# An LSTM loop: who copies the state out of PSUM, and who makes the masked inputs

**Trace summary.** How to read it: one execution, slowest core, us unless ns; L and a number is a source line. 1 busy time by engine, 2 the same in 40 slices (tenths; PEclk the granted TensorE clock), 3 DMA queues, 4 the chain that set the end, 5 groups by cost and what they waited for, 6 DMA issues and landing times. The chain is left out here.

```text
span 2532.6 us, 51612 instructions
## 1 busy us (share of the span) xinstructions
PE 2196.1 (87%) x21892; PEld 1468.5 (58%) x21892; DVE 1339.5 (53%) x2386; ACT 899.4 (36%) x1837; POOL 457.3 (18%) x332
## 2 busy tenths in 40 slices
PE   6628759999699999758689999899999999999994
PEld 1213327888333333535467777777777777777774
DVE  7769664443655555365345454444544455454553
ACT  0035022332244444206244444344443444444441
POOL 0020131121122222022212122121211212112110
PEclk9969879999599999879689999999999999999996
DMA  9700032220200000000300100000000000100000
GB/s 391 325 8 0 20 97 69 69 70 3 87 1 0 0 0 0 15 26 1 130 1 3 51 1 20 35 20 35 1 20 35 20 34 1 53 1 1 1 1 9
DMA packets 16382, 104.93 MB, mean 41 GB/s; under 512 B 2628, under 2 KB 3652, under 8 KB 8512
## 3 DMA queue, kind: packets, MB, share of 16 engines
q1 hardware_dynamic: 16200, 102.23, 10.8%
HBM read 84.90 MB, written 0.52 MB: 34 GB/s over the span
## 5 line engine op out<-in xcount | busy, mean ns | idle before, releaser
L2548 PE MATMUL gh_psH<-gh_w,gh_zT 128*128 128x256 f32 x2048 | 519.2, 387 | 3.2 <-DVE gh_zT L2487 2.4
L2548 PEld LDWEIGHTS gh_psH<-gh_w,gh_zT 128*128 128x128 f32 x2048 | 360.3, 191 | 89.2 <-issue 54.2
L2381 POOL TENSOR_TENSOR gh_p<-gh_p,gh_tot 128x1600 f32<-128x1600 f32 x64 | 183.2, 2863 | 963.1 <-DVE gh_tot L2479 963.1
L2435 ACT ACTIVATE gh_pT<-gh_psR 100x512 f32<-100x512 f32 x256 | 146.8, 596 | 400.3 <-PE gh_psR L2607 400.1
L2477 DVE TENSOR_REDUCE gh_tot<-gh_p 128x16 f32<-128x1600 f32 x64 | 116.5, 1820 | 292.1 <-ACT gh_p L2442 292.1
L2565 PE MATMUL gh_psR<-g_xT,gh_qkv 128*128 128x128 f32 x2048 | 250.7, 282 | 17.2 <-issue 12.3
L2565 PEld LDWEIGHTS gh_psR<-g_xT,gh_qkv 128*128 128x128 f32 x2048 | 248.8, 196 | 22.4 <-issue 15.1
L2428 ACT ACTIVATE gh_qT<-gh_psR 128x512 f32<-128x512 f32 x256 | 152.7, 597 | 106.2 <-PE gh_psR L2565 106.2
L2467 DVE TENSOR_REDUCE gh_top<-gh_psS 128x16 f32<-128x1600 f32 x64 | 116.7, 1824 | 118.8 <-PE gh_psS L2589 118.8
L2607 PE MATMUL gh_psR<-ident,gh_p 128*100 128x128 f32 x1024 | 146.2, 275 | 8.5 <-ACT gh_v L2417 8.5
L1507 PE MATMUL lstm_psG<-lstm_w,lstm_hT 128*32 128x512 f32 x1024 | 135.7, 594 | 0.6 <-DVE lstm_hT L1438 0.6
(11 more groups left out here) (491 smaller groups left out, 3592.6 us busy)
## 6 DMA issues: line engine op xcount, KB each, us to landing
gene_ring<-in_genes SPq DMA_DIRECT2D x39, 1120.0 KB, 12.0
gh_w<-in_g_w SPq DMA_DIRECT2D x8, 2048.0 KB, 8.1
delta_y_rolled<-delta_y SPq DMA_DIRECT2D x32, 448.0 KB
gh_qkv<-in_g_qkv SPq DMA_DIRECT2D x8, 1161.0 KB, 5.1
lstm_w<-in_lstm SPq DMA_DIRECT2D x1, 4608.0 KB, 14.4
g_pre<-in_g_pre SPq DMA_DIRECT2D x1, 1600.0 KB, 6.7
delta_w<-in_delta SPq DMA_DIRECT2D x1, 1408.0 KB, 7.1
switch_w<-in_switch SPq DMA_DIRECT2D x1, 1240.0 KB, 5.8
```

Source lines behind the costliest of these rows:

```text
L2381: nc.gpsimd.tensor_tensor(PR[:, b, :, :, :], PR[:, b, :, :, :], tot[:, b, :, :].unsqueeze(3).broadcast_to([P, SPANS, 4, LATENT]), ALU.mult ...
L2435: rounds(t, k, SPANS, lambda r, bank: a(PT[:, r, :, :].rearrange("p a b -> p (a b)"), bank[0:LATENT, :], ACT.Copy))
L2548: ins = mm(psH[:, 0:FF2], zT[:, h, :, :].rearrange("p r t -> p (r t)"), W1[:, t.out_group, h, :], start=h == 0, stop=h == GHEADS - 1)
```

**Starting point.**

| what | value |
|---|---|
| time, median of 3 runs | 2532.86 us (2530.82 to 2533.07) |
| time of the profiled execution, and its span | 2534.39 us, 2532.6 us |
| recurrent products (line 1507): first and last weight load | 693.1 and 1019.9 us |
| 700 to 860 us: busy TensorE, VectorE, ScalarE, GpSimd | 152.45, 95.00, 69.03, 34.54 of 160.00 us |
| granted TensorE clock, 700 to 860 us | 1.00 |
| state's copy by VectorE (line 1438), median | 0.290 us |
| GpSimd's masked inputs (line 1310) that start at 858.83 us | 0.78 us |
| GpSimd's weighting of the picked rows (line 1319) at 858.47 us | 0.40 us |

**Task.**

```python
mask = (top_idx.T[:, None, :] == jnp.arange(E)[None, :, None])       # K=2 picks, E=8 experts
expert_x = (mask[..., None] * flat_x[None, None]).reshape(K, E, S_, B_, I_)   # S_=64 steps, B_=16
def step(carry, xt):                                                 # per pick and expert
    h, c = carry
    gates = xt @ Wi + h @ Wh + b
    i_, f_, g_, o_ = jnp.split(gates, 4, axis=-1)
    c = jax.nn.sigmoid(f_) * c + jax.nn.sigmoid(i_) * jnp.tanh(g_)
    h = jax.nn.sigmoid(o_) * jnp.tanh(c)
    return ((h, c), h @ Wo + bo)
y = jnp.einsum('ken,nk,keno->no', mask, rw, out)
```

**Patch.** The copy of the state moves from VectorE to ScalarE, where it stands between the sigmoid of the other group's output gate and the tanh of that group's cell. The masked inputs move from GpSimd to VectorE, one instruction per group, behind the group's new cell and ahead of its new state; TensorE waits for them group by group. GpSimd keeps the weighting of the picked rows and starts it when the picks of two steps before are done. The last step no longer transposes its state.

```diff
@@ GpSimd
-                if first >= 1:
-                    pool.wait_ge(gates_ps[1], t)
+                if first >= 2:
+                    pool.wait_ge(s["pickps"], t - 1)
                 nc.gpsimd.tensor_tensor(
                     pick[:, parity, :, :], w("same").unsqueeze(1).broadcast_to([P, GROUPS, MEMBERS * PLACES]),
                     coefR[:, :, bass.ds(t, 1)].broadcast_to([P, GROUPS, MEMBERS * PLACES]), ALU.mult
                     ).then_inc(s["pick"], 1)
-                if more(t):
-                    if first < 2:
-                        pool.wait_ge(gates_ps[1], t + 1)
-                    masked_inputs(t + 2, parity)
@@ ScalarE
                     a(outg[:, g, :], psG[:, 2 * parity + g, 3 * P:GATES], ACT.Sigmoid).then_inc(gates_read[g], 1)
+                    if g == 1 and not last:
+                        act.wait_ge(h_ps[0], t + 1)
+                        a(hT[:, 0, :], psH[:, 0, 0:P], ACT.Copy).then_inc(h_T[0], 1)
+                    if g == 0 and first >= 1:
+                        act.wait_ge(h_ps[1], t)
+                        a(hT[:, 1, :], psH[:, 1, 0:P], ACT.Copy).then_inc(h_T[1], 1)
                     act.wait_ge(cell_new[g], t + 1)
                     a(cellt[:, g, :], cell[:, g, :], ACT.Tanh).then_inc(cell_tanh[g], 1)
@@ VectorE
+            def masked_inputs(t, parity, g):
+                tracks = slice(g * TRACKS // GROUPS, (g + 1) * TRACKS // GROUPS)
+                v.tensor_tensor(
+                    xm[:, parity, tracks, :], maskB[:, tracks, bass.ds(t * PLACES, PLACES)],
+                    XT[:, bass.ds(t * PLACES, PLACES)].unsqueeze(1).broadcast_to([P, TRACKS // GROUPS, PLACES]),
+                    ALU.mult).then_inc(xm_made[g], 1)
...
                     v.tensor_tensor(cell[:, g, :], cell[:, g, :], ig[:, g, :], ALU.add).then_inc(cell_new[g], 1)
+                    if more(t):
+                        masked_inputs(t + 2, parity, g)
                     dve.wait_ge(gates_read[g], t + 1)
                     dve.wait_ge(cell_tanh[g], t + 1)
                     v.tensor_tensor(hrow[:, g, :], outg[:, g, :], cellt[:, g, :], ALU.mult).then_inc(h_row[g], 1)
-                    dve.wait_ge(h_ps[g], t + 1)
-                    v.tensor_copy(hT[:, g, :], psH[:, g, 0:P]).then_inc(h_T[g], 1)
@@ TensorE
-                    for j in range(MEMBERS):
-                        dims = slice(j * TRACK_ROWS, (j + 1) * TRACK_ROWS)
-                        ins = mm(psH[dims, g, 0:P], hrow[:, g, dims], c.ident[:, :], start=True, stop=True)
-                    ins.then_inc(h_ps[g], 1)
+                    if not last:
+                        for j in range(MEMBERS):
+                            dims = slice(j * TRACK_ROWS, (j + 1) * TRACK_ROWS)
+                            ins = mm(psH[dims, g, 0:P], hrow[:, g, dims], c.ident[:, :], start=True, stop=True)
+                        ins.then_inc(h_ps[g], 1)
...
                     if more(t):
-                        if g == 0:
-                            pe.wait_ge(s["xm"], t + 3)
+                        pe.wait_ge(xm_made[g], t + 3)
                         pe.wait_ge(gates_read[g], t + 1)
                         inputs(parity, g)
```

More of the change, by code:

```diff
@@ L1259, in lstm_experts @@
                  "bdve",
-                 "bothps", "bothT", "spread", "rps", "coefR", "idb", "padded", "split", "moved", "memb", "zero", "xm", "pick",
+                 "bothps", "bothT", "spread", "rps", "coefR", "idb", "padded", "split", "moved", "memb", "zero", "pick",
                  "pickps", "hsel", "out", "ord")
         s = {k: c.sem("lstm_" + k) for k in names}
-        gates_ps, forget, cand_in, gates_read, cell_in, cell_new, cell_tanh, h_row, h_T, h_ps = (
+        xm_made, gates_ps, forget, cand_in, gates_read, cell_in, cell_new, cell_tanh, h_row, h_T, h_ps = (
             [c.sem(f"lstm_{k}{g}") for g in range(GROUPS)]
-            for k in ("gates", "forget", "cand", "gates_read", "cell_in", "cell_new", "cell_tanh", "h_row", "h_T",
+            for k in ("xm", "gates", "forget", "cand", "gates_read", "cell_in", "cell_new", "cell_tanh", "h_row", "h_T",
                       "h_ps"))
@@ L1302, in _ @@
             nc.gpsimd.tensor_copy(member[:, :], w("member")).then_inc(s["memb"], 1)
-            pool.wait_ge(s["xT"], 2)
-            pool.wait_ge(s["bact"], TRACKS)
-            pool.wait_ge(s["bdve"], TRACKS)
             pool.wait_ge(s["coefR"], 1)
[L1308 to L1313, removed]
             def body(t, parity, first, last):
-                if first >= 1:
-                    pool.wait_ge(gates_ps[1], t)
+                if first >= 2:
+                    pool.wait_ge(s["pickps"], t - 1)
                 nc.gpsimd.tensor_tensor(
@@ L1322, in body @@
                     ).then_inc(s["pick"], 1)
-                if more(t):
-                    if first < 2:
-                        pool.wait_ge(gates_ps[1], t + 1)
-                    masked_inputs(t + 2, parity)
-            masked_inputs(0, 0)
-            masked_inputs(1, 1)
             steps(pool, body)
@@ L1424, in _ @@
             dve.wait_ge(s["zero"], 2)
+            dve.wait_ge(s["xT"], 2)
+            dve.wait_ge(s["bact"], TRACKS)
+            dve.wait_ge(s["bdve"], TRACKS)
+            def masked_inputs(t, parity, g):
[4 more added lines that the diff above has]
+                    ALU.mult).then_inc(xm_made[g], 1)
             def body(t, parity, first, last):
@@ L1436, in body @@
                     v.tensor_tensor(hrow[:, g, :], outg[:, g, :], cellt[:, g, :], ALU.mult).then_inc(h_row[g], 1)
-                    dve.wait_ge(h_ps[g], t + 1)
-                    v.tensor_copy(hT[:, g, :], psH[:, g, 0:P]).then_inc(h_T[g], 1)
+            for step in range(2):
+                for g in range(GROUPS):
+                    masked_inputs(step, step, g)
             steps(dve, body)
@@ L1540, in _ @@
             for t in range(2):
-                pe.wait_ge(s["xm"], t + 1)
                 for g in range(GROUPS):
+                    pe.wait_ge(xm_made[g], t + 1)
                     inputs(t, g)
```

**Estimate beforehand.** VectorE's and ScalarE's path from gates to state was taken to bound the loop, TensorE close behind. Of 0.61 us waiting per step 0.16 us counted as lost: 63 x 0.45 = 28 us saved, 2505 us, between 2496 and 2518.

**Outcome.** The edit saved 0.87% of the run time.

The changed kernel takes 2510.7 us (median of 4 runs, 2509.92 to 2514.48), the kernel before 2532.97 us in the same rounds: ratio 0.9913, 95% interval 0.9899 to 0.9928. That is 22.3 us less.

A forecast was written before the change was run, and what follows sets the result against it.

The forecast's parts named there:

- The wait for the state sets the pace, and TensorE is close behind: LSTM loop: of 5.19 us per step TensorE works 4.58 us and waits 0.61 us for the new state.
- Masked inputs fit into VectorE's wait ahead of the state: LSTM loop: masked inputs, about 0.3 us, fit into VectorE's wait of 0.45 us ahead of the state's product.
- The way to a slower kernel: LSTM loop: masked inputs take 0.78 us per half, ScalarE's copy delays 0.1 us per half-step: about 2545 us; slower: 0.04.
- The copy frees 0.36 us per half-step, more than the 0.30 us that TensorE waits in one: LSTM loop, gates to state: the copy off VectorE frees about 0.36 us per half-step, against TensorE's wait of 0.30 us.
- The collision with GpSimd: LSTM loop: a VectorE product meeting GpSimd's masked inputs took 0.77 us instead of about 0.28; once per step, this goes.
- 0.16 us per step lost to the weighting and late weight loads: LSTM loop: 0.16 us per step counted as lost, as GpSimd's 0.40 us weighting remains and the copy may delay weight loads.

**Why the prediction was right, and in which terms it was not.**

The forecast was 2505 us, 28 us saved, and 22.3 us were measured. The main cause is the one named: masked inputs and state's copy left the path from a group's gates to its new state, on which TensorE waited. The loop's step fell from 5.19 to 4.92 us, 16.8 us in the profiled pair, and most of it by the masked inputs, whose move by itself gave 0.23 of the 0.27 us: with them on GpSimd, one product of VectorE took about 0.7 or 0.77 us instead of 0.28 in nearly every step. But the loop gave less than forecast, and code behind it gave and took what was not forecast at all.

- **The wait for the state sets the pace, and TensorE is close behind: right.** With TensorE waiting for no state (a kernel that leaves the recurrence out) the step was 4.61 us, against 4.58 us forecast from the starts of its stages. But the wait was set at 0.61 us per step from a mean that holds the loop's slow start; in the middle of the loop a step took 5.13 us, so about 0.05 us of it was no wait for the state.
- **Masked inputs fit into VectorE's wait ahead of the state: right.** They take 0.28 us per half, against about 0.3 forecast, and 0.24 us of the wait stay. The way to a slower kernel, that a half would take as long as GpSimd took for the whole and that the copy on ScalarE would delay tanh or recurrent products, is ruled out: these come no later than before.
- **The copy frees 0.36 us per half-step, more than the 0.30 us that TensorE waits in one: mis-sized.** The 0.36 us were there, and the cell product does start 0.36 us earlier. But the 0.30 us were a mean of unlike halves: TensorE waited 0.45 us in the half-step in which VectorE met GpSimd's masked inputs (2.74 us long against 2.29 us of its own work) and 0.10 us in the other. The copy's move alone gave 0.08 us per step: it took the 0.10 us, and in the half-step with the collision nothing, since there the product ends only when GpSimd's instruction is done. Moving the masked inputs alone gave 0.23 us per step. The collision with GpSimd was the large term and the copy the small one; the forecast put its number on the copy and none on the collision.
- **0.16 us per step lost to the weighting and late weight loads: mis-sized.** Of the 0.61 us that the forecast let TensorE wait in a step 0.27 us were saved, so 0.34 us were not. The weighting was named, but not what it does: released by the picks, it began as VectorE was in its cell products, and held one of them, 0.49 us for 0.28. With the weighting held back until group 1's state was made, the same kernel took 2495.5 us at 4.66 us per step. So 0.26 us of the 0.34 us belonged to the time at which one GpSimd instruction started, and in the middle of the loop its step was then 4.58 us, TensorE's own work: nothing was left for late weight loads.
- **Left out: 7.5 us in grouped attention.** The last step's transposes, dropped because nobody reads them, shortened TensorE's program by 28 instructions net, and the loop of a later layer came to lie better: the stop behind each of its two jumps shrank from 4.4 and 4.1 us to 1.3 and 0.8 us. The kernel before without these transposes gained 7.7 us with its LSTM step unchanged, and the changed kernel with them put back had the long stops again (4.1 us each) and took 2519.4 us, about 7 us more by the ratios to the kernel before of the same rounds.
- **Left out: 5.1 us lost behind the loop.** The granted clock fell to 0.50 there and three of eight tiles of the output product took 3.8 us instead of 2.05. With matmuls put into TensorE's idle stretches of the last two steps all tiles took 2.05 us. Whether the idle stretches bring the fall, or the change has any part in it, is open: the clock fell in every trace, sometimes behind the product, and of two traces with the old loop and end one had no slow tile and one had one of 3.2 us.

A last 4.3 us of the profiled pair lie behind grouped attention's loop, where the granted clock stood at 0.50 for different stretches in different traces. No run was made on it, and it is not put down to the change. The time came out inside the range, but the loop alone would have given 16.8 of the 28 us, about 2516 us; that it came within 6 us of the forecast and not within 11 is luck, made in a layer that the forecast did not look at.

**What to carry to other kernels.**

Where a span has slack on one engine, look at the start times of GpSimd's instructions as well as at their length: one wait that put a 0.40 us instruction into VectorE's idle time took 16.3 us off this loop, about as much as the whole change had. Before a wait is averaged over a step, measure its halves apart: here 0.45 and 0.10 us had a mean of nearly 0.30 us, and a gain of 0.36 us in each half was worth 0.08 us in the step. Cut the two traces at the same marks before a gain is put down to the edit; here a third of the measured gain lay in a layer that the diff does not touch. A loop whose jump back shows idle time that the profile calls "issue" is worth a test with a few more instructions ahead of it: 24 of them saved 11.9 us here, as 32 fewer saved 7.7 us.

**What the runs showed of the hardware that was not expected.**

A longer program can be faster: 24 waiting instructions took 2534.8 us to 2523.0 us, because a loop's start came to lie elsewhere among the fetched instructions, with a stop of over 4 us gone behind each of two jumps. The stops end 1.2 to 1.5 us after a packet of the instruction queue has landed. When GpSimd and a product of VectorE meet, the one that starts second is the longer one, on either engine: GpSimd's masked inputs took 0.67 us, and VectorE's product 0.67 us instead of 0.28, where GpSimd began first; they took 0.78 us where a product of VectorE ran already, and the next product 0.77 us (kernel before, 740 to 950 us). And a shorter path into a collision gains little: with the copy moved alone, VectorE began group 1's products earlier, but the state came only 0.08 us earlier after the group's sigmoid.
